# Attention probabilities turned in 32x32 blocks by VectorE and multiplied in sixteen 32x32 parts of TensorE

**Trace summary.** The page is one execution under the profiler, slowest core; times in us unless marked ns, Lnnn a source line. Parts: engine busy times, 40 slices in busy tenths (PEclk is TensorE's granted clock), DMA queues, the critical chain, the costliest instruction groups (busy, mean ns, idle before and its releaser), DMA issues.

```text
span 1651.8 us, 31690 instructions
## 1 busy us (share of the span) xinstructions
PE 1577.8 (96%) x10716; PEld 1232.6 (75%) x10716; DVE 1189.1 (72%) x3787; ACT 1024.9 (62%) x2381; POOL 736.4 (45%) x1607
## 2 busy tenths in 40 slices
PE   4799999999999999999999999999999999999987
PEld 3677878778787877878687787877878777787855
DVE  6586876859687686866859687686867868687663
ACT  2266583856739566593856748576593856748473
POOL 0055362544526355362644526365362644626362
PEclk7799999999999999999999999999999999999999
DMA  4000000000000000010000000000010000000000
GB/s 159 1 14 27 14 20 23 25 27 27 27 14 14 26 27 27 14 36 17 15 27 26 27 14 14 26 27 27 13 40 14 14 27 26 27 14 14 1 14 13
DMA packets 30191, 39.52 MB, mean 24 GB/s; under 512 B 2000, under 2 KB 21456, under 8 KB 30032
## 3 DMA queue, kind: packets, MB, share of 16 engines
q1 hardware_dynamic: 30032, 37.49, 6.9%
HBM read 29.10 MB, written 8.39 MB: 23 GB/s over the span
## 4 chain that ended last, share of the span: by engine, by line
PE 92%; ACT 3%; DVE 3%; issue 1%; POOL 0%; DMA 0%; SPq 0%; ACTq 0%; POOLq 0%; DVEq 0%
PE bank L366 28%; PE bank L386 27%; PE bank L468 14%; PE bank L461 8%; PE bank L479 7%; PE bank L490 4%; PE bank L399 3%; ACT ht L539 1%; PE bank L421 1%; ACT probs_t L609 0%; DVE g L781 0%; DMA probs_t<-in_L_gnn_bk_dram 0%; ACT scores L597 0%; ACT ctx_n L616 0%; DVE z L732 0%
## 5 line engine op out<-in xcount | busy, mean ns | idle before, releaser
L665 POOL TENSOR_SCALAR scores<-scores,inverse 128x512 f32<-128x512 f32 x512 | 382.0, 750 | 134.4 <-DVE inverse L837 131.5
L832 DVE CUSTOM_DVE_ANT_0 scores<-bank,adj 128x512 f32<-128x512 f32 x512 | 335.1, 683 | 79.4 <-PE bank L461 79.3
L597 ACT ACTIVATE scores<-scores,minus_peak 128x512 f32<-128x512 f32 x512 | 368.5, 724 | 30.4 <-POOL minus_peak L660 30.4
L646 POOL TENSOR_SCALAR var_eps<-mean_var 128x1 f32<-128x1 f32 x256 | 66.9, 261 | 572.2 <-DVE mean_var L718 570.6
L609 ACT COPY probs_t<-bank 128x512 f32<-128x512 f32 x512 | 281.4, 595 | 62.6 <-PE bank L468 62.4
L468 PEld LDWEIGHTS bank<-ident,scores 128*128 128x128 f32 x2048 | 227.6, 140 | 95.9 <-issue 39.8
L468 PE MATMUL bank<-ident,scores 128*128 128x128 f32 x2048 | 279.5, 276 | 3.0 <-POOL scores L665 3.0
L386 PE MATMUL bank<-gg,alpha 128*128 128x257 f32 x1024 | 238.7, 386 | 5.2 <-DVE alpha L793 2.7
L386 PEld LDWEIGHTS bank<-gg,alpha 128*128 128x128 f32 x1024 | 193.1, 192 | 44.5 <-issue 17.8
L539 ACT ACTIVATE ht<-bank 128x512 fp32r<-128x512 f32 x128 | 71.0, 594 | 173.3 <-PE bank L399 173.3
L366 PE MATMUL bank<-wg,ht 128*128 128x258 f32 (+1 forms) x768 | 165.8, 352 | 12.7 <-DVE dmax L887 12.1
(11 more groups left out here) (112 smaller groups left out, 2510.0 us busy)
## 6 DMA issues: line engine op xcount, KB each, us to landing
adj<-in_adj_dram SPq DMA_DIRECT2D x16, 1024.0 KB, 5.3
x_raw<-in_x_dram SPq DMA_DIRECT2D x16, 512.0 KB, 3.9
out_dram<-x SPq DMA_DIRECT2D x16, 512.0 KB, 2.9
probs_t<-in_L_gnn_Wk_dram SPq DMA_DIRECT2D x4, 256.0 KB, 6.4
probs_t<-in_L_gnn_Wv_dram SPq DMA_DIRECT2D x2, 256.0 KB, 6.2
probs_t<-in_L_gnn_W_dram SPq DMA_DIRECT2D x1, 512.0 KB, 5.8
probs_t<-in_L_gnn_bk_dram SPq DMA_DIRECT2D x3, 128.0 KB, 6.9
...
```

Of the source, the lines that this page charges most:

```text
L597: act.activation(scores[:, s, :], scores[:, s, :], ACT.Exp, bias=minus_peak[:, s:s + 1], accum_out=sums[:, s:s + 1]).then_inc(done["exp"], 1)
L665: pool.tensor_scalar(scores[:, s, :], scores[:, s, :], inverse[:, s:s + 1], 0.0, ALU.mult, ALU.add)\
L832: dve.tensor_tensor_reduce(scores[:, s, :], bank[b][:, :], adj[par][:, r, :], MASK_SCALE, LOWEST, ALU.mult, ALU.max, peak[:, s:s + 1]).the ...
```

**Timings so far.**

| | before |
|---|---|
| time, median of three runs | 1653.53 us (1653.0 to 1654.75) |
| profiled execution | 1653.57 us, span 1651.8 us |
| TensorE matmuls busy | 1577.8 us (96%) |
| VectorE busy | 1189.1 us (72%) |
| ScalarE busy | 1024.9 us (62%) |
| GpSimd busy | 736.4 us (45%) |
| chain that ended last, by engine | PE 92%, ACT 3%, DVE 3%, issue 1% |

**Reference program.**

```python
h = jnp.maximum(_layernorm(x, axis=-1), 0.0)
q, k, v = (proj(Wq, bq), proj(Wk, bk), proj(Wv, bv))       # (16, 8, 512, 32)
scores = jnp.einsum('bhqd,bhkd->bhqk', q, k) * SCALE
mask = (adj_matrix + bond_matrix)[:, None, :, :]           # both are adj here
attn = jax.nn.softmax(scores * mask, axis=-1)
ctx = jnp.einsum('bhqk,bhkd->bhqd', attn, v)
x = x + jnp.einsum('bse,fe->bsf', ctx.transpose(0, 2, 1, 3).reshape(b, seq_len, EMBED_DIM), Wo) + bo
```

**Modification.** The tile is no longer turned by TensorE and copied by ScalarE. VectorE turns it in 32x32 blocks from `scores` straight into `flipped` (`flip`); a block of 32 keys then lies on the 32 partitions that its 32 queries had. For the product, the 32 queries on partition quarter `a` need the values of every block of 32 keys on that quarter, so twelve copies between quarters put the values into `v_parts` once per graph (`spread`). `weight` multiplies 32x32 pieces of values with 32x128 pieces of probabilities: head by head in four column parts, quarter by quarter in four row parts, each quarter into a bank of its own. It is cut into 4 steps per group of heads in the list. `ctx` gathers from four banks.

With it: the ring of `scores` goes from 8 to 5 tiles; `q`, `k`, `v` are held once and not twice; `k_out` and `v_out` go from VectorE to ScalarE; the leaky ReLU of layer 0 (`e_low` on ScalarE and `e_max` on VectorE) and the one of layer 1 (`t_max` on VectorE) become one ScalarE Prelu each (`e_pre`, `t_pre`); the products `alpha0` and `alpha1` go from VectorE to GpSimd; `si` and `s1` read one weight column repeated 128 times in place of a stored block; and ORDER is another list.

```diff
-RING = 8
-UNIT = 8
+RING = 5
+GROUP = HG * NT
+HB = N // HD
+STEPS = 4
+HALVES = 3
...
-        probs_t = sb("probs_t", [P, 2, HG, NT, 2 * P])
+        flipped = sb("flipped", [P, HALVES, HG, HB, NT // 2, HD])
+        v = sb("v", [P, NT, D])
+        v_parts = sb("v_parts", [P, HG - 1, NT, D])
...
+        def values_of(a, b):
+            mine = slice(a * HD, (a + 1) * HD)
+            ahead = (b - a) % HG
+            return v_parts[mine, ahead - 1, b // HG, :] if ahead else v[mine, b // HG, :]
...
+                elif name == "spread":
+                    sp.wait_ge(done["weight"], at("weight", 2 * STEPS - 1, g - 1))
+                    sp.wait_ge(done["v_out"], at("v_out", 1, g))
+                    for to in range(HG):
+                        for ahead in range(1, HG):
+                            lo = (to + ahead) % HG * HD
+                            sp.dma_start(v_parts[to * HD:(to + 1) * HD, ahead - 1, :, :],
+                                         v[lo:lo + HD, :, :]).then_inc(s_v_parts, 16)
...
-                elif name == "turn":
-                    to = take(part)[0]
-                    pe.wait_ge(done["scale"], at("scale", i, g))
-                    for c in range(NT):
-                        last = pe.transpose(to[:, c * P:(c + 1) * P], scores[:, i % RING, c * P:(c + 1) * P], ident[:, :])
-                    last.then_inc(done["turn"], 1)
                 elif name == "weight":
-                    for c in range(NT):
-                        for head in range(HG):
-                            lo = group * P + head * HD
-                            last = pe.matmul(to[head * HD:(head + 1) * HD, 0:2 * P], v[par][:, c, lo:lo + HD],
-                                             probs_t[:, i % 2, head, c, :], start=(c == 0), stop=(c == NT - 1))
+                    if step == 0:
+                        to_w = take(part)
+                        pe.wait_ge(s_v_parts, 16 * SPREADS * (g + 1))
+                        pe.wait_ge(done["flip"], at("flip", GROUP * group + GROUP - 1, g))
+                    for b in range(HB * step // STEPS, HB * (step + 1) // STEPS):
+                        for head in range(HG):
+                            lo = group * P + head * HD
+                            for a in range(HG):
+                                mine = slice(a * HD, (a + 1) * HD)
+                                last = pe.matmul(to_w[a][head * HD:(head + 1) * HD, 0:P], values_of(a, b)[:, lo:lo + HD],
+                                                 flipped[mine, both, head, b, :, :].rearrange("p h r n -> p h (r n)"),
+                                                 start=(b == 0), stop=(b == HB - 1))
...
-                    act.activation(alpha[:, i, :], row, ACT.Identity, scale=0.2, bias=sj_low[:, i:i + 1])\
-                        .then_inc(done["e_low"], 1)
+                    act.activation(alpha[:, i, :], row, ACT.Prelu, alpha=0.2, bias=sj[:, i:i + 1])\
+                        .then_inc(done["e_pre"], 1)
+                elif name == "t_pre":
+                    act.wait_ge(done["t_tanh"], at("t_tanh", i, g))
+                    act.activation(alpha[:, i, :], alpha[:, i, :], ACT.Prelu, alpha=0.1).then_inc(done["t_pre"], 1)
...
-                elif name == "p_copy":
-                    act.copy(probs_t[:, unit % 2, head, :, half * P:(half + 1) * P],
-                             bank[b][:, :].rearrange("p (c n) -> p c n", n=P)).then_inc(done["p_copy"], 1)
...
+                elif name == "alpha0":
+                    pool.tensor_tensor(alpha[:, i, :], alpha[:, i, :], adj_t[par][:, i, :], ALU.mult)\
+                        .then_inc(done["alpha0"], 1)
...
-                elif name == "e_max":
-                    dve.scalar_tensor_tensor(out=alpha[:, i, :], in0=row, scalar=sj[:, i:i + 1],
-                                             in1=alpha[:, i, :], op0=ALU.add, op1=ALU.max).then_inc(done["e_max"], 1)
...
                 elif name == "mask":
                     if i >= RING:
-                        dve.wait_ge(done["turn"], at("turn", i - RING, g))
+                        dve.wait_ge(done["flip"], at("flip", i - RING, g))
...
+                elif name == "flip":
+                    r, head = i // HG % NT, i % HG
+                    if i == GROUP // 2:
+                        dve.wait_ge(done["weight"], at("weight", 2 * STEPS - 1, g - 1))
+                    if i == GROUP + GROUP // 2:
+                        dve.wait_ge(done["weight"], at("weight", STEPS - 1, g))
+                    half = halves_of(g, i // GROUP)[r // 2]
+                    dve.wait_ge(done["scale"], at("scale", i, g))
+                    dve.transpose(flipped[:, half, head, :, r % 2, :],
+                                  scores[:, slot(g, i), :].rearrange("p (b n) -> p b n", n=HD))\
+                        .then_inc(done["flip"], 1)
```

More of the change, by code:

```diff
@@ L29 @@
 TILES = H * NT
-RING = 8
-UNIT = 8
-ORDER = """
[L36 to L84, removed]
@@ new lines @@
+RING = 5
[3 more added lines that the diff above has]
+HALVES = 3
+ORDER = """
+    x1:0:2 x1:1:2 scale:23:3 stats1:0:2 hop2:3:2 mask:27:3 mix2:2:2 var1:0:2 stats1:1:2 x1:2:2 var1:1:2 mix2:3:2
+    stats1:2:2 x1:3:2 exp:25:3 negate:26:3 inverse:25:3 weight:0:3 scale:24:3 rstd1:0:2 rstd1:1:2 var1:2:2
+    rstd1:2:2 weight:1:3 stats1:3:2 weight:2:3 norm1:0:2 var1:3:2 flip:23:3 exp:26:3 inverse:26:3 weight:3:3
+    ctx:0:3 norm1:1:2 rstd1:3:2 ctx:1:3 norm1:2:2 norm1:3:2 scale:25:3 scale:26:3 negate:27:3 flip:24:3
+    score:7:3 flip:25:3 mask:28:3 turn_h1:0:2 negate:28:3 turn_h1:1:2 turn_h1:2:2 ctx:2:3 mask:29:3 exp:27:3
+    negate:29:3 inverse:27:3 mask:30:3 exp:28:3 turn_h1:3:2 flip:26:3 inverse:28:3 scale:27:3 high1:0:2 low1:0:2
+    high1:1:2 ctx:3:3 negate:30:3 exp:29:3 low1:1:2 mask:31:3 inverse:29:3 flip:27:3 scale:28:3 exp:30:3
+    negate:31:3 scale:29:3 exp:31:3 inverse:30:3 y:0:2 s1:0:2 flip:28:3 scale:30:3 y_copy:0:2 inverse:31:3 y:1:2
+    y:2:2 scale:31:3 s1_copy:0:2 t_tanh:0:2 y_copy:1:2 flip:29:3 flip:30:3 flip:31:3 weight:4:3 y_copy:2:2
+    t_tanh:1:2 t_pre:0:2 t_tanh:2:2 weight:5:3 weight:6:3 t_pre:1:2 t_exp:0:2 t_exp:1:2 weight:7:3 alpha1:0:2
+    t_pre:2:2 ctx:4:3 y:3:2 ctx:5:3 x3:3:4 ctx:6:3 alpha1:1:2 ctx:7:3 y_copy:3:2 out2:0:3 x_out2:0:3 t_exp:2:2
+    alpha1:2:2 stats3:0:3 t_tanh:3:2 out2:1:3 var3:0:3 t_pre:3:2 t_exp:3:2 alpha1:3:2 stats3:1:3 agg1:0:2
+    var3:1:3 x_out2:1:3 agg1:1:2 stats3:2:3 var3:2:3 stats3:3:3 rstd3:0:3 var3:3:3 norm3:0:3 rstd3:1:3
+    turn_h3:0:3 rstd3:2:3 norm3:1:3 turn_h3:1:3 norm3:2:3 turn_h3:2:3 store:0:4 rstd3:3:3 norm3:3:3 inv2:0:2
+    scale2:0:2 x2:0:2 turn_h3:3:3 agg1:2:2 inv2:1:2 high3:0:3 stats2:0:2 scale2:1:2 high3:1:3 low3:0:3 var2:0:2
+    low3:1:3 x2:1:2 agg1:3:2 stats2:1:2 z:0:3 z:1:3 inv2:2:2 scale2:2:2 x2:2:2 inv2:3:2 rstd2:0:2 var2:1:2
+    scale2:3:2 dinv:0:3 x2:3:2 rstd2:1:2 stats2:2:2 var2:2:2 norm2:0:2 stats2:3:2 norm2:1:2 load_x:0:1 var2:3:2
+    rstd2:2:2 z:2:3 turn_h2:0:2 rstd2:3:2 z:3:3 norm2:2:2 z_copy:0:3 norm2:3:2 stats0:0:1 turn_h2:1:2
+    turn_h2:2:2 z_copy:1:3 z_copy:2:3 var0:0:1 rstd0:0:1 stats0:1:1 z_copy:3:3 turn_h2:3:2 high2:0:2 high2:1:2
+    low2:0:2 low2:1:2 var0:1:1 stats0:2:1 rstd0:1:1 load_adj:0:1 adj3:0:3 qk:0:2 q_out:0:2 stats0:3:1 var0:2:1
+    rstd0:2:1 var0:3:1 qk:1:2 rstd0:3:1 norm0:0:1 norm0:1:1 k_out:0:2 deg:0:1 adj3:1:3 x_bias:0:2 score:0:2
+    mix3:0:3 turn_h0:0:1 norm0:2:1 norm0:3:1 turn_h0:1:1 deg:1:1 deg:2:1 mix3:1:3 turn_h0:2:1 x3:0:3 x3:1:3
+    mask:0:2 turn_h0:3:1 negate:0:2 mask:1:2 mask:2:2 mask:3:2 adj3:2:3 high0:0:1 exp:0:2 negate:1:2 inverse:0:2
+    turn_adj:0:1 low0:0:1 negate:2:2 mix3:2:3 score:1:2 high0:1:1 scale:0:2 adj3:3:3 exp:1:2 low0:1:1
+    inverse:1:2 turn_adj:1:1 negate:3:2 exp:2:2 turn_adj:2:1 mask:4:2 x3:2:3 x_bias:1:2 flip:0:2 inverse:2:2
+    scale:1:2 negate:4:2 exp:3:2 adj_copy:0:1 exp:4:2 inverse:3:2 scale:2:2 mask:5:2 flip:1:2 negate:5:2
+    adj_copy:1:1 flip:2:2 g_c:0:1 x_bias:2:2 exp:5:2 adj_copy:2:1 scale:3:2 mask:6:2 mask:7:2 si:0:1 inverse:4:2
+    negate:6:2 mix3:3:3 negate:7:2 scale:4:2 qk:2:2 inverse:5:2 g_bias:0:1 flip:3:2 g_c:1:1 score:2:2
+    si_copy:0:1 exp:6:2 exp:7:2 inverse:6:2 flip:4:2 g_bias:1:1 scale:5:2 e_pre:0:1 q_out:1:2 e_pre:1:1
+    scale:6:2 g_c:2:1 inverse:7:2 flip:5:2 mask:8:2 scale:7:2 turn_adj:3:1 e_exp:0:1 g_ab:0:1 mask:9:2
+    adj_copy:3:1 flip:6:2 mask:10:2 negate:8:2 exp:8:2 negate:9:2 inverse:8:2 mask:11:2 g_bias:2:1 flip:7:2
+    e_exp:1:1 x_bias:3:2 g_c:3:1 negate:10:2 qk:3:2 scale:8:2 exp:9:2 score:3:2 exp:10:2 g_copy:0:1 g_ab:1:1
+    alpha0:0:1 inverse:9:2 deg:3:1 flip:8:2 v:0:2 k_out:1:2 negate:11:2 mask:12:2 g_bias:3:1 scale:9:2 e_pre:2:1
+    exp:11:2 alpha0:1:1 e_exp:2:1 inverse:10:2 negate:12:2 g_copy:1:1 mask:13:2 inverse:11:2 exp:12:2 scale:10:2
+    flip:9:2 negate:13:2 exp:13:2 scale:11:2 flip:10:2 alpha0:2:1 mask:14:2 inverse:12:2 negate:14:2 e_pre:3:1
+    inverse:13:2 scale:12:2 g_ab:2:1 mask:15:2 g_ab:3:1 v_out:0:2 flip:11:2 flip:12:2 negate:15:2 exp:14:2
```

(144 more changed lines are left out.)

66 lines of the change are left out of this document (18 added, 48 removed).

**Effect.** Run time went up by 10.3%.

The changed kernel takes 1825.76 us (median, 1820.58 to 1826.89) against 1653.95 us beside it: a ratio of 1.1033, 95% interval 1.1017 to 1.1048. The forecast was 1515 us, between 1430 and 1650 us. Numbers of one execution come from the profiled one, with a span of 1824.9 us.

The account below looks back on a forecast made before the run. The prediction took TensorE to bound the kernel: about 1420 us busy (1174.5 us left plus 246 us of new product), plus 74 us idle, plus about 20 us for coupling with VectorE, gave 1515 us, range 1430 to 1650 us.

Parts of the forecast that it names:

- 15 ns a pair: New product on TensorE: each pair of weight load and matmul put at 15 ns, 246 us, an estimate between two bounds.
- an ideal of 7 ns: New product on TensorE: half the columns and sixteen matmuls side by side give 113 us in all, 7 ns each.
- the 60 ns of the tightest row: TensorE's matmuls and weight loads: the tightest row seen is 60 ns each; none shows the new product's pace.
- the strongest way to the slower side: TensorE issues small pairs no faster than one in 30 ns: product 490 us, time about 1740 us; chance of slower 0.24.
- 1174.5 us for the rest: TensorE's busy time 1577.8 us less 279.5 us of transposes and 123.8 us of the old product leaves 1174.5 us.
- the 94 us allowed: Added to TensorE's busy time: the 74 us it idles now plus about 20 us for tighter coupling with VectorE.
- (forecast 350): VectorE gains 512 flips at the 683 ns of the mask on the same shape, 350 us.
- (1295): VectorE, after gaining flips and giving up other work, ends near 1295 us, behind TensorE but close.
- (850): ScalarE loses its 512 copies and stays near 850 us, so it does not bound.
- (860): GpSimd gains 128 products at some 0.75 to 1.2 us, to about 860 us, so it does not bound.

**Why the prediction was wrong.**

**The main cause.** The new product consists of 16384 pairs of weight load and matmul in place of 2048, and TensorE runs them faster than its instructions are delivered. Instructions come in packets of 16 KB, 128 pairs; the trace shows 128 matmuls in 1.9 us, then mostly 1.3 to 2.1 us without any, over and over, 3.4 to 4.0 us for each packet. The product's matmuls are busy for 264.9 us, and TensorE stands still for another 159.1 us between them, waiting for nothing that the profile shows: 424 us for a product that took 123.8 us before. TensorE's idle time rose from 74.0 to 279.9 us, and 162.6 us of these 206 are such waits. With half as many matmuls of twice the columns the changed kernel took 1585.3 us, 240 us less, and these waits fell to 21 us. With nothing done to the kernel before but its product cut from 2048 into 16384 matmuls, it took 1978.0 us against 1654.2 us, with 197 us of such waits. Neither the sixteen parts of the array nor VectorE is needed for the loss.

**The step that failed.** The forecast put the new product at 15 ns a pair, 246 us, between an ideal of 7 ns and the 60 ns of the tightest row. As a pace of bursts this was right: 264.9 us / 16384 is 16 ns. As the pace of the whole product it was wrong, since a burst ends with the packet: 424 us / 16384 is 26 ns a pair over the whole run, and about 30 ns from burst to burst. The sum had no term for this standstill. The trace of the kernel before could not show it: there its densest pairs took 60 ns each, and TensorE hardly waited on issue (1% of the chain). The forecast named a pace of 30 ns a pair as the strongest way to the slower side, with 490 us for the product and 1740 us in all. That is close to what happened, but it was given a chance of 0.24, which was low for a pace that no row had come near.

**The second error: subtracting busy times.** The forecast took the groups' busy times from TensorE's total, 1577.8 - 279.5 - 123.8, and left 1174.5 us for the rest. The rest was 1545.0 - 264.9 = 1280 us after the change, 105.6 us more, and 1301 us with three quarters of the product left out. Two things are in it. Consecutive matmuls overlap in the pipeline: the busy times of the lines of the kernel before add up to 1711.5 us, 134 us more than the total. After the change this overlap is only 71 us (68 with half the matmuls and with a quarter of the product, but 135 when the kernel before only had its product cut small). So 63 us of what the groups show were never there to be saved. The other 42.5 us are lines whose work did not change and which took longer, 1350.7 in place of 1308.3 us.

**The sum of the miss.** Forecast and span are 310 us apart. Waits on issue are 163 us of it, the rest of TensorE's work 106 us, other waits 23 us beyond the 94 us allowed, and the product's own busy time 19 us. Without the waits on issue alone the kernel would have taken about 1662 us, an estimate by subtraction: within a per cent of the kernel before, but with none of the gain of 138 us that was forecast. The slower case came out 86 us under the measured time; its 490 us for the product were 66 us too much, and hid part of the 106 us. That it came near was in part luck.

**The clock.** TensorE's granted clock was 0.942 in the mean after the change, against 0.986 before. Its two levels in the records are 1.2 and 2.4 GHz, half and full speed, so it ran at half for about 212 us in place of 46. What comes behind standstills ran slower: the 384 matmuls for y, unchanged, in the kernel before and then in the changed one:

```profile
L366 PE MATMUL bank<-wy,ht 128*128 128x258 f32 x384 | 50.2, 288 | 0.0
```

```profile
L393 PE MATMUL bank<-wy,ht 128*128 128x258 f32 x384 | 74.0, 340 | 33.6 <-ACT ht L568 29.0 <-DVE ht L780 2.5 <-ACT ctx L656 2.1
```

All matmuls of that source line together were busy for 532.5 in place of 509.3 us, the output projection 70.1 in place of 61.7 us. Which standstills cost the clock is settled only in part. In the kernel before, cutting the product into 16384 matmuls added 197 us of waits on issue and left the other waits as they were (67.9 and 69.6 us), and the clock fell from 0.986 to 0.939: the cut alone was enough. In the changed kernel waits on issue are not needed for it: with a quarter of the product the waits on issue are 6 us, and the clock is lower still, 0.931, with 168 us of other waits.

**What was right.** The flips took 345.5 us (forecast 350), VectorE was busy for 1244 us (1295), ScalarE 863 (850), GpSimd 870 (860), and none of them is busy for more than 68% of the span. With seven eighths of the turning left out VectorE's busy time fell by 172 us and the kernel's by 29.5. And part of the gain is there once the instructions arrive: with 8192 matmuls in place of 16384 it is 68 us faster than the kernel before, about half of the 138 us that were forecast. That run computes another product, though. In this layout a matmul can't be lengthened: its 128 columns are all the queries (512 / 4) that a quarter of the partitions holds of one head.

**What is left open.** The order around the gaps: with hops and y placed between the steps of the product, the kernel took 1791.2 us and not the expected 1717, since other waits rose by 42 us while those on issue fell by 88. Whether another order would hide all gaps wasn't tried. The other waits of the changed kernel, 111.5 us in place of 69.6 us, were not taken apart: the largest are those of matmuls on `ht` and `h` (31.7 and 25.7 us). The new list, the ring of 5 and the single `q`, `k`, `v` were not tried by themselves; TensorE's waits for flips come to 7.9 us.
